# Bias additions by the tile, and low parts of mixing weights at a later place, in a perceiver layer

### What does this kernel compute?

```python
x = x + xattn(layernorm(x), ctx, w_q, w_kv, w_out, b_out)      # 16 heads of 64
x = x + mix(layernorm(x), ...) # below
x = x + relu(layernorm(x) @ w1 + b1) @ w2 + b2
# mix: shifted = x one token earlier
k_in = x * time_mix_key + shifted * (1 - time_mix_key)         # v_in, r_in alike
k, v, r = k_in @ Wk.T, v_in @ Wv.T, sigmoid(r_in @ Wr.T)
# recurrence over tokens in exp(k), exp(k)*v with decay exp(-exp(time_decay))
out = (r * wkv) @ Wo.T + bo
```

### What does the change do?

GpSimd adds a bias tile by tile, four instructions of 256 columns instead of one of 1024, and the semaphores count tiles. On VectorE the low parts of the mixing weights go to later places in its list: KEY from ahead of pair 10 to ahead of pair 14, RECEPTANCE from ahead of pair 12 to ahead of pair 16, VALUE from ahead of pair 13 and the output mixing weights from ahead of pair 15 to behind pair 17. In SyncE's list three more pairs are loaded ahead of `w1`.

```diff
@@ SyncE
-            for n in range(11, 17):
+            for n in range(11, 20):
                 load(n)
             sp.wait_ge(sq_lo_done, 13)
             sp.dma_start(w1_raw, w1.rearrange("(k p) n -> p k n", p=P)).then_inc(w1_in, 16)
-            for n in range(17, 27):
+            for n in range(20, 27):
                 load(n)
@@ GpSimd
             def add_bias(c, which, done):
-                tiles = resid[:, c * CTT:(c + 1) * CTT, :]
-                row = bias[:, which:which + 1, :].broadcast_to([P, CTT, DM])
-                nc.gpsimd.tensor_tensor(tiles, tiles, row, ALU.add).then_inc(done, 1)
+                for t in range(c * CTT, (c + 1) * CTT):
+                    nc.gpsimd.tensor_tensor(resid[:, t, :], resid[:, t, :], bias[:, which, :], ALU.add).then_inc(done, 1)
@@ VectorE
             def add_attended(c):
-                dve.wait_ge(x_biased, c + 1)
+                dve.wait_ge(x_biased, (c + 1) * CTT)
...
             def add_mixed(c, half):
-                dve.wait_ge(mixed_biased, c + 1)
+                dve.wait_ge(mixed_biased, (c + 1) * CTT)
...
             def add_fed(c):
-                dve.wait_ge(fed_biased, c + 1)
+                dve.wait_ge(fed_biased, (c + 1) * CTT)
...
-            add_attended(0); mix_weights_lo(KEY); o_lo(10); at(9); variance(0, 0); o_lo(11); at(10); inverse(0, 0); normal(0, 0)
-            mix_weights_lo(RECEPTANCE); o_lo(12); at(11)
-            turned_lo(0, 0, 0); mix_weights_lo(VALUE); o_lo(13); at(12); o_lo(14); at(13); turned_lo(0, 0, 1); out_mix_weights_lo(); o_lo(15); at(14); o_lo(16); at(15); o_lo(17); at(16)
+            add_attended(0); o_lo(10); at(9); variance(0, 0); o_lo(11); at(10); inverse(0, 0); normal(0, 0); o_lo(12); at(11)
+            turned_lo(0, 0, 0); o_lo(13); at(12); mix_weights_lo(KEY); o_lo(14); at(13); turned_lo(0, 0, 1); o_lo(15); at(14); mix_weights_lo(RECEPTANCE)
+            o_lo(16); at(15); o_lo(17); at(16); mix_weights_lo(VALUE); out_mix_weights_lo()
             add_attended(1); variance(0, 1); o_lo(18); at(17); o_lo(19); inverse(0, 1); normal(0, 1); o_lo(20); at(18); o_lo(21); at(19)
```

### What does the profiler show before the change?

How to read it: one execution, slowest core, us unless ns; L and a number is a source line. 1 busy time by engine, 2 the same in 40 slices (tenths; PEclk the granted TensorE clock), 3 DMA queues, 4 the chain that set the end, 5 groups by cost and what they waited for, 6 DMA issues and landing times.

```text
span 2394.6 us, 44090 instructions
## 1 busy us (share of the span) xinstructions
PE 2296.1 (96%) x13696; PEld 2099.9 (88%) x13696; DVE 1834.8 (77%) x3670; ACT 1545.8 (65%) x2690; POOL 1603.1 (67%) x798
## 2 busy tenths in 40 slices
PE   4968999999999999999999999999999999989899
PEld 3647998999999999999999999999999998878788
DVE  7767777777777777777777777777777777779884
ACT  4655666666666676766666766676666666555444
POOL 2006787888888888888888888888888886421111
PEclk9989999999999999999999999999999999999999
DMA  5867888888888888888888888888888886886000
GB/s 156 238 201 168 196 195 194 197 198 199 201 201 200 202 200 199 199 197 199 199 200 200 200 201 200 202 201 199 201 199 199 200 198 162 210 198 172 14 10 27
DMA packets 384766, 438.93 MB, mean 183 GB/s; under 512 B 81856, under 2 KB 355648, under 8 KB 384704
## 3 DMA queue, kind: packets, MB, share of 16 engines
q1 hardware_dynamic: 368880, 427.23, 75.4%
q10 hardware_dynamic: 15824, 10.91, 1.9%
HBM read 167.42 MB, written 52.43 MB: 92 GB/s over the span
## 4 chain that ended last, share of the span: by engine, by line
PE 49%; POOL 21%; issue 12%; DVE 5%; SPq 4%; ACT 1%; DMA 0%; ACTq 0%; POOLq 0%; DVEq 0%
PE p_scores L1462 20%; PE p_acc L1478 13%; POOL p_pt_lo L771 11%; PE p_acc L1480 6%; SPq L655 3%; POOL p_nat L798 3%; POOL p_q_lo L783 3%; POOL p_ct_lo L779 2%; PE p_scores L1582 2%; POOL p_ct_hi L790 2%; PE p_cols L1524 2%; PE p_scores L1628 2%; PE p_cols L1615 2%; PE p_scores L1540 1%; PE p_acc L1482 1%
## 5 line engine op out<-in xcount | busy, mean ns | idle before, releaser
L771 POOL TENSOR_TENSOR p_pt_lo<-p_landed,p_pt_hi 128x768 fp32r<-128x768 f32 x504 | 991.5, 1989 | 320.7 <-ACT p_pt_hi L913 320.7
L1478 PE MATMUL p_acc<-p_nat,p_pt_hi 128*128 128x384 f32 x3024 | 888.1, 361 | 8.9 <-POOL p_pt_lo L771 7.7
L1480 PE MATMUL p_acc<-p_nat,p_pt_lo 128*128 128x192 f32 x3024 | 758.9, 251 | 0.0
L1462 PE MATMUL p_scores<-p_ct_hi,p_q_hi 128*128 128x512 f32 (+2 forms) x2048 | 705.4, 348 | 26.6 <-DVE p_ct_hi L1401 13.8
L949 ACT ACTIVATE p_prob<-p_scores,p_negmax 128x800 f32<-128x800 f32 (+1 forms) x512 | 471.4, 926 | 399.3 <-DVE p_negmax L1213 399.2
L1462 PE MATMUL p_scores<-p_ct_hi,p_q_lo 128*128 128x512 f32 (+2 forms) x2048 | 704.6, 347 | 0.0
L1478 PEld LDWEIGHTS p_acc<-p_nat,p_pt_hi 128*128 128x128 f32 x3024 | 568.4, 188 | 16.8 <-POOL p_pt_lo L771 8.8
L1480 PEld LDWEIGHTS p_acc<-p_nat,p_pt_lo 128*128 128x128 f32 x3024 | 577.9, 191 | 0.0
L913 ACT ACTIVATE p_pt_hi<-p_landed 128x768 fp32r<-128x768 f32 x504 | 398.5, 838 | 163.1 <-PE p_acc L1482 123.8
L1462 PEld LDWEIGHTS p_scores<-p_ct_hi,p_q_hi 128*128 128x128 f32 x2048 | 390.2, 191 | 72.6 <-issue 14.2
L1221 DVE STREAM_TRANSPOSE turned<-p_prob 128x1536 f32<-128x1536 f32 x256 | 452.7, 1768 | 0.0
(11 more groups left out here) (228 smaller groups left out, 3117.3 us busy)
## 6 DMA issues: line engine op xcount, KB each, us to landing
p_landed<-turned SPq DMA_DIRECT2D x2032, 104.0 KB, 2.3
resid<-in_ctx SPq DMA_DIRECT2D x128, 288.0 KB, 4.9
o_scratch<-resid SPq DMA_DIRECT2D x256, 96.0 KB, 2.7
qk_scratch<-p_out_a SPq DMA_DIRECT2D x16, 1024.0 KB, 4.6
p_stage<-qk_scratch SPq DMA_DIRECT2D x31, 512.0 KB, 3.9
p_stage<-qk_scratch SPq DMA_DIRECT2D x62, 256.0 KB, 4.3
p_stage<-in_ctxT SPq DMA_DIRECT2D x31, 401.0 KB, 4.6
p_stage<-in_ctxT SPq DMA_DIRECT2D x62, 200.5 KB, 5.5
```

The costliest lines, as they stand in the source:

```text
L771: nc.gpsimd.tensor_tensor(pt_lo[:, t0:t1, :, :], by_tile(slot, t0, t1), bits(pt_hi[:, t0:t1, :, :]), ALU.subtract).then_inc(pt_lo_done, 1)
L1462: last = nc.tensor.matmul(scores[:, S0 + lo:S0 + hi], w, x, start=m == 0, stop=m == len(terms) - 1)
L1478: nc.tensor.matmul(acc[k % 2][:, 0:2 * DC], pt_hi[:, t, :, :].rearrange("p i x -> p (i x)"), x[:, t, :], start=t == 0, stop=False, skip_gr ...
L1480: nc.tensor.matmul(acc[k % 2][:, 0:DC], pt_lo[:, t, :, :].rearrange("p i x -> p (i x)"), x[:, t, 0:DC], start=False, stop=False, skip_grou ...
```

### How fast was the old version?

| | us |
|---|---|
| median of 3 runs (lowest, highest) | 2396.36 (2393.26, 2397.3) |
| the profiled execution: its time, its span | 2396.41, 2394.6 |
| TensorE busy, matmuls | 2296.1 (96%) |
| VectorE busy | 1834.8 (77%) |
| ScalarE busy | 1545.8 (65%) |
| GpSimd busy | 1603.1 (67%) |
| GpSimd, bias additions (x12) | 35.6 |

### Did it help?

About level: a run takes 0.18% less time than it did.

| | before | after |
|---|---|---|
| median of 22 runs (lowest, highest), us | 2397.27 (2393.26, 2401.84) | 2392.85 (2387.93, 2400.72) |
| span of the profiled execution, us | 2394.6 | 2391.0 |

The ratio is 0.9982, with a 95% interval of 0.9974 to 0.999: 4.4 us less, where 8.0 us were forecast. The direction held, the time lies 1.2 us inside the upper end of the range, and the size was about half.

What follows compares the result with a forecast made beforehand. In the last 300 us TensorE was taken to idle for VectorE's low parts at three places. Gains of 2.6 + 0.7 + 2.2 + 3.2 = 8.7 us, less 1.7, plus about 1, net 8.0: 2388.4 us, range 2383.5 to 2394.0.

Steps and rivals of the forecast that it cites:

- GpSimd and VectorE take turns by instruction, so short additions hold VectorE for less: Bias additions in the last 300 us: four short ones should hold each VectorE instruction about 0.6 us, not up to 2.4.
- the 2.99 us of low parts of mixing weights: VectorE under the next bias addition: the low parts of two mixing weights were read as taking 2.99 us.
- Pair 8 is ready 2.6 us earlier, with 0.6 us of wait left: TensorE's first wait, 3.19 us: pair 8 ready 2.6 us earlier, leaving a wait of about 0.6 us.
- Pair 10 gains 0.7 us, because the low parts of weights leave: TensorE's 1.06 us wait at pair 10: low parts of weights leave, layer norm stays, 0.7 us counted.
- Pair 12 gains 2.2 us: TensorE's 3.93 us wait: weights no longer ahead, addition interleaves, about 1.7 us kept, a gain of 2.2 us.
- 3.2 us from the clock, 1.6 behind each long wait: TensorE behind the two long waits: shorter waits keep full clock, about 1.6 us each time, 3.2 us.
- 1.7 us given back by the postponed low parts and w1's later load: VALUE's low parts ahead of the second chunk's residual, w1's load just before pair 20's: 1.7 us taken back.
- 1 us from the later additions: Bias additions later in the kernel: about 1 us more gained.
- the 8.7 us forecast for pair 8 to the stretch just behind pair 12: Sum of gains at pairs 8, 10, 12 and from the clock: 2.6 + 0.7 + 2.2 + 3.2 = 8.7 us.

### Why the prediction had the side right and the size half

The measured change is -4.4 us (ratio 0.9982, 0.9974 to 0.999), where -8.0 us were forecast. The main cause that it is no more is that the DMA engines are busy throughout while pairs 8 to 12 of the heads are loaded (DMA share 1.14 and 1.12 in the two windows from 2102 to 2114 us). TensorE had a wait for VectorE taken away (pair 8, 3.19 to 0.64 us) and got one that goes back to transfers in its place (pair 10, 1.06 to 4.27 us). The evidence is a pair of kernels, one of before and one with the change, in which three quarters of the bytes of these five loads were left out. The changed one was 7.8 us faster than the old one, while the old one gained only 0.7 us from the missing bytes (ratio 0.9997, 0.9988 to 1.0005). The profiles of this light pair differ by 8.26 us, of which 5.84 lie between pairs 7 and 12; with all bytes the profiles differ by 4.00 us, of which 1.17 lie there. The stretches show it, not the total times: the 7.8 us have an uncertainty of some 5 us either way.

Point by point:

- *GpSimd and VectorE take turns by instruction, so short additions hold VectorE for less.* Right. Under long additions the two parts of pair 8's subtraction took 5.3 us together, under short ones 2.6 us (1.48 and 1.22 us, where 1.22 and 0.69 us are usual); just ahead of pair 30 the two parts went from 3.65 to 2.54 us. One row was misread, the 2.99 us of low parts of mixing weights: it is two instructions for one mixing weight, not the low parts of two weights, and the longest hold of a single instruction in this stretch of the old timeline is 2.1 us, not 2.4 (2.84 us where 0.69 is usual); neither is a term of the sum. The Trainium skill, in "SBUF — State Buffer", section "Who interferes with whom", says that a VectorE instruction with two inputs in SBUF contends with a GpSimd instruction that reads SBUF, and one with at most one such input outside the modes with two ports does not. By that rule the trace agrees: a subtraction with one input in PSUM took 0.69 us in the middle of the additions (at 2104.05 us), and 0.68 us at 2116.80 us, away from them.
- *Pair 8 is ready 2.6 us earlier, with 0.6 us of wait left.* Right in the profile of the changed kernel: 2.55 us earlier from pair 7 on, wait 0.64 us. In two other kernels with short additions its own load was late: the wait was 2.88 us with the short additions alone, and 2.15 us with pair 11's load held back.
- *Pair 10 gains 0.7 us, because the low parts of weights leave.* This is the step that failed. They left, but pair 10 then waited for its high part, and ScalarE for the squares of the mixing weights (1.36 us) and for pair 10's own load (1.95 us). The sum has no term for transfers, for which ScalarE did not wait in this stretch of the old profile. There the DMA share was already 1.13 and 1.15, and pair 10 had landed only some 2.9 us ahead of ScalarE's step on it, less than the 4.2 us (2.6 and 1.6) by which the forecast moved TensorE forward up to there.
- *Pair 12 gains 2.2 us.* The gain was 1.13 us with all bytes (3.93 to 2.80 us), and 1.69 us (to 2.24 us, from 3.93 in the old kernel treated alike) with three quarters of the bytes of the five loads left out.
- *3.2 us from the clock, 1.6 behind each long wait.* The first slow stretch went, as forecast: granted clock 1.00 where it was 0.90 and 0.82. But the 4.27 us wait brought another, 0.74 from 2114 to 2120 us, and behind pair 12's wait it stayed (0.89 and 0.83 before, 0.87 and 0.84 after, from 2126 to 2138 us). The nine products that open pairs 8, 10 and 12 took 3.70, 2.34 and 3.44 us before and 2.33, 3.86 and 2.50 after, 0.8 us less together. In the changed kernel with three quarters of the bytes of the five loads left out, the clock stayed at 1.00 up to 2120 us, and was 0.83 and 0.88 in the 12 us behind.
- *1.7 us given back by the postponed low parts and w1's later load.* Not so: pair 12 to pair 20 takes 39.97 us before and 39.94 after, with nearly the same granted clock behind pair 12 both times. ScalarE did wait 1.46 us for pair 20's load, but TensorE was still busy with earlier work. With the new order of the low parts alone the kernel was 4.3 us faster than before (1.7 to 7.2).
- *1 us from the later additions.* It was 2.8 us: 1.52 between pairs 20 and 30 and 1.28 behind it. Between pairs 20 and 30 the five profiles with short additions took 66.99 to 67.61 us, the three with long ones 68.51 to 68.85. Behind pair 30 three profiles with short additions took 151.7 us and the three with long ones 153.0, but the two others with short ones took 153.3 and 154.2, so that part does not come every time.

So the 8.7 us forecast for pair 8 to the stretch just behind pair 12 became 1.2 us (pair 7 to pair 20). The total came to half of the forecast because two other terms were wrong the other way: 1.8 us too few expected from the later additions, and 1.7 us never given back. That they made up for so much is luck. With them as forecast, the 1.2 us would have left 0.5 us of gain, about 2395.9 us (an estimate from the profiles), which lies outside the range of 2383.5 to 2394.0.

How pair 10 came to land later than before (12.4 us behind its issue, not 10.2) is shown in part. A VectorE that is faster with pair 8 lets pair 11's load go out 2.1 us earlier, and that transfer runs beside pair 10's. With pair 11 held back, pair 10's last piece landed in 8.2 us and the kernel took 2392.13 us, ratio 0.9959 (0.9943 to 0.9975) to before. With three of the four squares moved behind pair 12's load it took 2390.89 us, ratio 0.9959 (0.9944 to 0.9974), though pair 10 still took 12.3 us. By middles both ratios are 5.5 us better than the changed kernel's, and their intervals just touch its own. The profiles show less: from pair 7 to its end TensorE took 286.53 and 287.67 us, against 288.05 in the changed kernel, so how much either of the two is worth is open. The Trainium skill, in "DMA: Bandwidth & Descriptors", section "Issuing engines are not separate DMA queues", says that transfers run on the same 16 DMA engines and interleave whichever engine issued them. Here pair 10 is issued by ScalarE and pair 11 by SyncE, and the shorter landing of the first with the second held back agrees with that.

What stays open is which load is late in a given execution. ScalarE waited for pair 8's load in three profiles (2.27, 1.64 and 1.49 us), for pair 9's in four (2.26 to 2.45 us), for pair 10's in two (1.95 and 2.71 us) and for pair 11's in two (0.65 and 3.31 us). All of these are kernels with the change or a part of it and all bytes; the two kernels with the five loads cut to a quarter, and the one before, had no such wait among these pairs. With one profile of each it is not known how often the old kernel has one.

### What carries over to other kernels?

Where a change takes a wait away, look at what the next engine back would wait for if everything came that much earlier: a DMA share near 1 in the same windows can be a bound even when no engine waits for a transfer, and an engine that frees a buffer earlier also issues the next load into the same full engines. To see whether transfers cap a gain, cut their bytes in both kernels and compare the two differences, stretch by stretch. Where VectorE is the one waited for, an addition on GpSimd that holds it is worth issuing in short pieces: here that took 2.7 us off one of VectorE's steps and 1.1 us off another.

### What did the runs show of the hardware?

- The same wait of TensorE may or may not cost clock. At pair 25 a wait of 2.02 us was followed in the old kernel by nine products in 2.33 us at a granted clock of 1.00 (2.4 GHz), and in the kernel with pair 11 held back by nine in 3.87 us at 0.57, most of them at the lower level (1.2 GHz, 0.5). At pair 30 a wait of 3.48 us in the old kernel was followed by nine in 2.33 us (1.00), one of 1.79 us in the changed kernel by nine in 3.82 us (0.55). In both slow cases TensorE had run at 1.00, without a gap, right up to the wait. So a price in clock, read from one profile for one wait, is no sure term of a sum.
- The short additions made GpSimd's own work longer: 48 additions of one tile were busy for 48.0 us, 12 of four tiles for 35.6 us. An estimate of what was added by taking turns with VectorE: four additions of one tile that met little of it, at 2162.90 us, took 2.83 us, so 48 of them would take 34 us, and the other 14 us would be waiting. It cost nothing where the first two additions meet the critical path: VectorE took up their sums at 2109.35 us without a wait. The line of the page after the change:

```profile
L861 POOL TENSOR_TENSOR resid<-resid,p_bias 128x256 f32<-128x256 f32 x48 | 48.0, 1031 | 209.4 <-DVE p_xn L1326 161.7
```

- In the changed kernel with three quarters of five loads left out, pair 10's transfers landed 3.6 to 4.6 us behind their issue, against 7.6 to 12.4 us with all bytes. A load with all its bytes issued at 2116.9 us, in a window with a DMA share of 0.42, landed in 3.8 to 4.1 us. So about half of pair 10's landing time or more is other transfers.
